# Attention's first span: row maxima from fp32 q and k of four even heads on four row tiles

## What was changed

The units of the first span take q and k from two fp32 tiles that ScalarE copies straight from the PSUM products of Q0 and K0, 16 rows of a head at each multiple of 32 partitions: heads 0, 2, 4, 6, one to a row tile. So the first group becomes the even heads and the second the odd ones. Units of the first span go head by head within a block of 128 queries, over three PSUM pairs. K1, V0 and V1 are projected after units 5, 10 and 13, and VectorE splits Q1 and K1 after units 2 and 7. The sync queue handles the first span's maxima before it stores the parts of heads 8 to 15. In the diff one line, which makes a semaphore, is left out.

```diff
@@ -181,7 +181,8 @@
 
 
     LATENT, Q0, K0, Q1, K1, V0, V1 = range(7)
-    PAIR_OF = (2, 3, 0, 1, 2, 3, 0)
+    PAIR_OF = (2, 3, 2, 3, 3, 3, 3)
+    LAST_IN = [max((o for o in range(job) if PAIR_OF[o] == PAIR_OF[job]), default=None) for job in range(7)]
     QK = (Q0, K0, Q1, K1)
     LEAD = 3
     SPANS = 2 * NG
@@ -199,6 +200,7 @@
 
     BEFORE = [max((o for o in range(max(0, n - 8), n) if BANK[o] == BANK[n]), default=None) for n in range(len(BANK))]
 
+    SPLIT_AT, K1_AT, V_AT = (2, 7), 5, (10, 13)
     SCALE = float(HD) ** -0.5
     LO_ROWS = MAIN + REST + 3
     HI_REST, HI_MAX = 0, REST
@@ -234,7 +236,8 @@
         values = st.sb("values", [P, CB, T])
         sums = st.sb("sums", [P, CB, T])
         ps = [st.ps(f"p{i}", [P, PAIR]) for i in range(4)]
-        psM = ps[0:2]
+        psM = ps[0:3]
+        wide_q, wide_k = values[:, 1, 0:HALF], values[:, 0, :]
         psT = [ps[i][:, n * HALF:(n + 1) * HALF] for i, n in ((2, 0), (2, 1), (3, 0), (0, 0), (0, 1), (1, 0), (1, 1))]
         psO = ps[3][:, HALF:PAIR]
 
@@ -284,6 +288,12 @@
 
         half_of, group_of = (lambda j: j // NG), (lambda j: j % NG)
 
+        heads = lambda g: slice(g, 2 * GH, 2) if g < 2 else slice(g * GH, (g + 1) * GH)
+        head = lambda g, h: 2 * h + g if g < 2 else g * GH + h
+
+        buffer_of = lambda m: psM[m % 3 if m < UNITS else m % 2]
+        unit_of = lambda m: (m % GH, m // GH) if m < UNITS else (m % UNITS // HT, m % HT)
+
         @block.sync
         def _(sp):
             for h in range(2):
@@ -314,7 +324,7 @@
 
                 for first, count in runs:
                     sp.dma_start(tile[at:at + count * HD, :, :],
-                                 qk_parts[which, g * GH:(g + 1) * GH, first:first + count, :, cols]
+                                 qk_parts[which, heads(g), first:first + count, :, cols]
                                  .rearrange("h a d t -> (a d) h t")).then_inc(loaded, 16)
                     at += count * HD
 
@@ -352,10 +362,10 @@
 
             for f in range(CB):
                 nq, nk = both = (2 * f, 2 * f + 1)
+                if f > 0:
+                    max_rows(0)
                 for n, slot in ((nq, 0), (nk, 0), (nk, 2), (nq, 1), (nk, 1)):
                     store_part(n, slot, main_stored[n])
-                if f > 0:
-                    max_rows(0)
                 sp.wait_ge(main_stored[nq], 32)
                 load_q_main(both[0])
                 sp.wait_ge(main_stored[nk], 48)
@@ -384,7 +394,7 @@
                 sp.wait_ge(out_copied, j + 1)
                 g, cols = group_of(j), slice(half_of(j) * HALF, (half_of(j) + 1) * HALF)
                 for h in range(GH):
-                    at = (g % 2) * GH * HD + h * HD
+                    at = head(g, h) % (2 * GH) * HD
                     for tile, first in ((values, 0), (sums, HD)):
                         sp.dma_start(tile[at:at + HD, g // 2, cols], out[j % 2][h * VW + first:h * VW + first + HD, :])\
                             .then_inc(out_moved[j % 2], 16)
@@ -495,28 +505,31 @@
             nc.vector.memset(v[:, :, :, HD:VW], 1.0).then_inc(v_ones_ready, 1)
 
 
-            for n, job in enumerate(QK):
-                left = rest[n % 2]
+            def split(n):
+                job, left = QK[n], rest[n % 2]
                 dve.wait_ge(act_read, job + 1)
-                if n >= 2:
+                if n < 2:
+                    dve.wait_ge(wide_ready, n + 1)
+                else:
                     dve.wait_ge(low_ready, n - 1)
                 nc.vector.tensor_tensor(left, ps[PAIR_OF[job]][:, :], parts[:, n, 0, :], ALU.subtract)\
                     .then_inc(rest_ready, 1)
                 dve.wait_ge(rest_ready, n + 1)
                 nc.vector.tensor_copy(parts[:, n, 1, :], left).then_inc(mid_ready, 1)
+
             dve.wait_ge(maxima_zeroed, 1)
 
             def unit(m):
 
-                j, c = m // UNITS, m % UNITS
-                i = j % 2
+                j, (h, t) = m // UNITS, unit_of(m)
+                i, c = j % 2, h * HT + t
                 dve.wait_ge(scores_ready, m + 1)
-                if c == 0 and j >= 2:
+                if m % UNITS == 0 and j >= 2:
 
                     dve.wait_ge(maxT_ready, j - 1)
-                nc.vector.tensor_reduce(maxima[i][:, c:c + 1], psM[m % 2][:, :], AX.X, ALU.max, negate=True)\
+                nc.vector.tensor_reduce(maxima[i][:, c:c + 1], buffer_of(m)[:, :], AX.X, ALU.max, negate=True)\
                     .then_inc(maxima_read, 1)
-                if c == UNITS - 1:
+                if m % UNITS == UNITS - 1:
                     dve.wait_ge(maxima_read, m + 1)
                     if j >= 2:
 
@@ -538,8 +551,12 @@
                 nc.vector.tensor_tensor(attended[rows, c, cols], values[rows, c, cols], sums[rows, c, cols], ALU.mult)\
                     .then_inc(divided, 1)
 
+            for n in range(2):
+                split(n)
             for m in range(SPANS * UNITS):
                 unit(m)
+                if m in SPLIT_AT:
+                    split(2 + SPLIT_AT.index(m))
             for n in range(2 * CB - 2, 2 * CB):
                 for tile in range(HT):
                     divide(n, tile)
@@ -571,6 +588,10 @@
                     read(job, latent[:, :], ps[PAIR_OF[job]][:, :])
                 elif job in QK:
                     read(job, parts[:, QK.index(job), 0, :], ps[PAIR_OF[job]][:, :])
+                    if job == Q0:
+                        nc.scalar.activation(wide_q, ps[PAIR_OF[job]][:, 0:HALF], ACT.Copy).then_inc(wide_ready, 1)
+                    elif job == K0:
+                        nc.scalar.activation(wide_k, ps[PAIR_OF[job]][:, :], ACT.Copy).then_inc(wide_ready, 1)
                 else:
                     n = job - V0
                     read(job, v[:, HT * n:HT * (n + 1), :, 0:HD],
@@ -626,15 +647,15 @@
 
             def free(job):
 
-                old = job - 4
-                if old >= 0:
+                old = LAST_IN[job]
+                if old is None:
+                    pe.wait_ge(xnT_ready, CB * (PAIR_OF[job] - 1))
+                else:
                     pe.wait_ge(act_read, old + 1)
                     if old in QK:
                         pe.wait_ge(rest_ready, QK.index(old) + 1)
-                elif PAIR_OF[job] >= 2:
-                    pe.wait_ge(xnT_ready, CB * (PAIR_OF[job] - 1))
-                else:
-                    pe.wait_ge(turned_copied, 3)
+                    if old == Q0:
+                        pe.wait_ge(wide_ready, 1)
 
             def project(job, weight, source, blocks, need):
                 free(job)
@@ -658,8 +679,9 @@
             project(Q0, lambda c: wqT[:, c, 0:P], half, CB, normed)
             project_k(K0, 0)
             project(Q1, lambda c: wqT[:, c, P:2 * P], half, CB, normed)
-            project_k(K1, 1)
-            for n, job in enumerate((V0, V1)):
+
+            def project_v(n):
+                job = (V0, V1)[n]
                 free(job)
                 for t in range(HT):
                     last_m = nc.tensor.matmul(ps[PAIR_OF[job]][:, t * D:(t + 1) * D],
@@ -670,15 +692,31 @@
             def unit(m):
 
 
-                j, c = m // UNITS, m % UNITS
-                g, h, t = group_of(j), c // HT, slice(c % HT * P, (c % HT + 1) * P)
-                if c == 0:
+                j, (h, tile) = m // UNITS, unit_of(m)
+                g, t = group_of(j), slice(tile * P, (tile + 1) * P)
+                if m == 0:
+                    pe.wait_ge(turned_copied, 3)
+                    pe.wait_ge(wide_ready, 2)
+                elif m == 2:
+                    pe.wait_ge(act_read, K0 + 1)
+                    pe.wait_ge(rest_ready, QK.index(K0) + 1)
+                elif 2 < m < UNITS:
+                    pe.wait_ge(maxima_read, m - 2)
+                elif m == UNITS:
+                    pe.wait_ge(maxima_read, m)
+                elif m > UNITS:
+                    pe.wait_ge(maxima_read, m - 1)
+                if j == 0:
+                    rows = slice(2 * HD * h, 2 * HD * h + HD)
+                    for cols in KEYS:
+                        mm = nc.tensor.matmul(buffer_of(m)[:, cols], wide_q[rows, t], wide_k[rows, cols], start=True, stop=True)
+                    mm.then_inc(scores_ready, 1)
+                    return
+                if m % UNITS == 0:
                     pe.wait_ge(main_loaded[g], KM_LOADS + QM_LOADS * (half_of(j) + 1))
-                if m >= 2:
-                    pe.wait_ge(maxima_read, m - 1)
-                nc.tensor.matmul(psM[m % 2][:, 0:HALF], q_lo[g][0:MAIN, h, t], k[0:MAIN, g, h, 0:HALF],
+                nc.tensor.matmul(buffer_of(m)[:, 0:HALF], q_lo[g][0:MAIN, h, t], k[0:MAIN, g, h, 0:HALF],
                                  start=True, stop=True)
-                nc.tensor.matmul(psM[m % 2][:, HALF:PAIR], q_hi[MAIN:P, g, h, t], k[MAIN:P, g, h, HALF:T],
+                nc.tensor.matmul(buffer_of(m)[:, HALF:PAIR], q_hi[MAIN:P, g, h, t], k[MAIN:P, g, h, HALF:T],
```

(12 more changed lines are left out.)

## The program it belongs to

```python
q = (x @ wq.T).reshape(b, s, NH, HD).transpose(0, 2, 1, 3)            # NH = 16, HD = 16
k = (x @ wk_a.T @ wk_b.T).reshape(b, s, NH, HD).transpose(0, 2, 1, 3)
v = (x @ wv_a.T @ wv_b.T).reshape(b, s, NH, HD).transpose(0, 2, 1, 3)
...
scores = jnp.einsum('bhqd,bhkd->bhqk', q, k) / np.float32(np.sqrt(HD))
attn = jax.nn.softmax(scores, axis=-1)
out = jnp.einsum('bhqk,bhkd->bhqd', attn, v)
```

## The kernel as it stood

| what | value |
|---|---|
| time, median of 3 runs (range) | 582.15 us (580.64 to 583.3) |
| the profiled execution, its time / span of its slowest core | 582.27 / 580.5 us |
| spans of the 8 cores | 570.3 to 580.5 us |
| TensorE matmul, VectorE, ScalarE, GpSimd busy | 81%, 76%, 65%, 41% |
| granted TensorE clock, 0 to 42 us / 42 to 60 us / 60 to 90 us / 90 to 150 us | 0.96 / 0.50 / 0.73 / 1.00 |
| share of DMA engines busy in the same stretches | 0.66 / 0.78 / 0.62 / 0.24 |

### One profiled run, no edit

One profiled execution on the slowest core, in us unless ns is written; L12 is line 12 of the kernel. 1 busy time (PEld: TensorE's weight loads), 2 busy tenths in 40 slices (PEclk: granted clock), 3 DMA queues, 4 the chain that ended last, 5 costly groups with the idle time before them and its releaser, 6 DMA issues. The chain is left out here.

```text
span 580.5 us, 7030 instructions; the slowest of 8 cores (570.3 to 580.5 us)
## 1 busy us (share of the span) xinstructions
PE 472.0 (81%) x2254; PEld 203.4 (35%) x2268; DVE 441.1 (76%) x529; ACT 374.7 (65%) x746; POOL 238.1 (41%) x231
## 2 busy tenths in 40 slices
PE   2935699999999999879877568788877889795696
PEld 2420022222222222164453334444433455352453
DVE  4639878988989872384465579858999999999553
ACT  1320177778778789604237499959999998884042
POOL 3140100003103000014011567768998999997240
PEclk9985589999999999875766667676888969999769
DMA  8568383031130000000006604423340340000002
GB/s 185 138 182 203 99 213 75 17 73 39 41 74 5 21 19 17 6 0 0 0 1 111 145 2 90 90 6 89 74 91 19 72 91 1 1 2 0 1 0 72
DMA packets 31337, 34.33 MB, mean 59 GB/s; under 512 B 8068, under 2 KB 21621, under 8 KB 31301
## 3 DMA queue, kind: packets, MB, share of 16 engines
q1 hardware_dynamic: 31301, 33.89, 25.9%
HBM read 23.96 MB, written 7.50 MB: 54 GB/s over the span
## 5 line engine op out<-in xcount | busy, mean ns | idle before, releaser
L603 ACT ACTIVATE attn_probs<-attn_p 128x512 f32<-128x512 f32 x256 | 132.5, 624 | 66.4 <-PE attn_p L693 52.2
L517 DVE TENSOR_REDUCE attn_maxima<-attn_p 128x1 f32<-128x1024 f32 x128 | 150.0, 1217 | 26.5 <-PE attn_p L681 24.4
L1125 POOL TENSOR_TENSOR scan_hc<-scan_h,scan_cq 128x512 f32<-128x512 f32 x96 | 121.1, 1273 | 26.0 <-DVE scan_h L1196 19.6
L1505 PE MATMUL scan_in<-const_ident,scan_inT 128*128 128x128 f32 x512 | 92.4, 319 | 44.1 <-DVE scan_h L1196 34.6
L1353 ACT ACTIVATE scan_decay<-scan_dtq,const_a 128x512 f32<-128x512 f32 x128 | 92.0, 719 | 22.2 <-DVE scan_h L1196 14.3
L1505 PEld LDWEIGHTS scan_in<-const_ident,scan_inT 128*128 128x128 f32 x512 | 66.7, 161 | 107.6 <-DVE scan_h L1196 67.9
L1196 DVE TENSOR_TENSOR_SCAN scan_h<-scan_decay,scan_in 128x512 f32<-128x512 f32 x64 | 75.4, 1206 | 6.1 <-PE scan_in L1505 5.6
L1196 DVE TENSOR_TENSOR_SCAN scan_h<-scan_decay,scan_carry,scan_in 128x512 f32<-128x512 f32 x64 | 78.0, 1267 | 0.0
L679 PE MATMUL attn_p<-attn_k,attn_q_lo 64*128 64x512 bf16 x128 | 54.9, 431 | 22.5 <-DVE attn_maxima L517 11.1
L1117 POOL TENSOR_TENSOR scan_inT<-scan_dtxT,scan_bT 128x1024 f32<-128x1024 f32 (+1 forms) x38 | 60.4, 1590 | 25.5 <-ACT scan_dtxT L1331 24.9
L707 PE MATMUL attn_p<-attn_probs,attn_v 128*32 128x512 f32 x512 | 69.0, 611 | 0.9 <-ACT attn_probs L603 0.8
(11 more groups left out here) (187 smaller groups left out, 596.7 us busy)
## 6 DMA issues: line engine op xcount, KB each, us to landing
scan_dtq<-dt_rows SPq DMA_DIRECT2D x32, 256.0 KB, 5.9
qk_parts<-attn_parts SPq DMA_DIRECT2D x16, 256.0 KB
attn_q_lo<-qk_parts SPq DMA_DIRECT2D x24, 128.0 KB, 3.2
attn_q_hi<-qk_parts SPq DMA_DIRECT2D x24, 128.0 KB, 4.0
attn_k<-qk_parts SPq DMA_DIRECT2D x24, 128.0 KB, 6.5
dt_rows<-scan_dt SPq DMA_DIRECT2D x8, 256.0 KB, 2.7
scan_cq<-c_rows SPq DMA_DIRECT2D x8, 256.0 KB, 9.8
const_x<-x SPq DMA_DIRECT2D x2, 512.0 KB, 6.4
```

What stands on the lines that cost most here:

```text
L517: nc.vector.tensor_reduce(maxima[i][:, c:c + 1], psM[m % 2][:, :], AX.X, ALU.max, negate=True)\
L603: nc.scalar.activation(probs[s % 2][:, h, :], psT[BANK[GH * s + h]], ACT.Exp, scale=SCALE)\
L1125: nc.gpsimd.tensor_tensor(hc[n % NHC][:, :], h[:, n % NH, :], cq[:, quad_of(n), span_of(chunk_of(n))], ALU.mult).then_inc(pool_weighed, 1)
L1505: tr = nc.tensor.transpose(bank(psI, n % NI)[:, t * P:(t + 1) * P], inT[:, m % 2, t, member, :, :].rearrange("p s c -> p (s c)"), const.id ...
```

## Expected

TensorE (26 us) and VectorE (24 us) bound the first span: maxima near 57 instead of 61.4 us. Less about 1 us for later stores and loads, plus 1 to 2 from the clock, about 5 us gained: 577 us (571 to 584).

## Timing with the edit

The edit cost 1.9% of the run time.

| | before | after |
|---|---|---|
| time, median (range) | 582.19 us (580.64 to 583.3, 4 runs) | 594.25 us (591.16 to 595.59, 4 runs) |
| ratio of the times, 95% interval | | 1.0189 (1.0161 to 1.0218) |
| profiled execution, time / span of the slowest core | 582.27 / 580.5 us (core 6) | 595.47 / 593.7 us (core 4) |
| attention's last copy begins, that core | 242.07 us | 255.71 us |
| from there to the end of the span | 338.4 us | 338.0 us |

In some executions of any of these kernels the cores of one die run at a lower clock and take longer; the times and ratios leave them out, in the experiments few are then left, and only the trace of the kernel with bf16 units and the old queue order is of such an execution.

The account below looks back on a forecast made before the run.

Parts of the forecast that it names:

- the wait for the shuffled rows: Before the first span's units: this wait goes; Q0's fp32 copy (0.5 us) and projection (3.6) put their start near 29.6 us.
- VectorE needs some 24 us: First span: 16 maxima of 1.14 us plus two splits of 1.2 + 1.6 us, together 24 us.
- TensorE needs 26 us: First span: units 21 us, K1, V0 and V1 5.4 us; maxima end near 57 us, scores start near 64.
- one price of 1.3 us: Each first-span unit: two fp32 products, 0.90 us each alone, partly overlapping on a shared row tile, about 1.3 us.
- the later stores and loads: Stores and loads of heads 8 to 15 come relatively later and may cost span 2's units about 1 us.
- a warmer TensorE: At the first steps, a warmer TensorE may give back 1 to 2 us.
- what happens at the first scores reaches the end: After the first scores attention keeps its order, so most of what they gain should reach the end.
- The way to the other side: First span: no tile overlap or falling clock, 1.8 us a unit, past 64 us; costs 3 us, 585; slower 0.12.

## Looking back

### Why the prediction was wrong

I forecast 577 us (571 to 584), a gain; the kernel took 594.25 us. The main cause is double. The queue's new order makes the maxima of span 1, the second span, wait behind the stores and loads of heads 8 to 15: put alone into the kernel before, it ended attention 8.1 us later, and every core stood 5.0 to 9.1 us at the start of span 1. And the first span's maxima end later, not earlier, since fp32 units and three projections share a TensorE that falls to half clock: units in bf16 brought the maxima forward by 13.1 us, V projected behind the units instead of among them by 6.1. With the stores ahead of the first maxima again and V behind the units, fp32 units kept, attention ended at 242.6 us, as before (242.5; medians of the eight cores), and the ratio to before was 0.9990 (0.9966 to 1.0013).

Point by point:

- That the wait for the shuffled rows goes, and the units start near 29.6 us: right, 29.64 us.
- That VectorE needs some 24 us for the maxima and the two splits: about right, 22 us, but it was not the limit; between 31.65 and 66.4 us it waited 3.94, 6.03 and 2.56 us for TensorE, which makes up the rest.
- That TensorE needs 26 us, 21 for the units and 5.4 for K1, V0 and V1: this step failed. Summed from the rows the sixteen units took 21.1 us (2.00 + 6.04 + 2.00 + 4.91 + 3.81 + 2.38), as estimated, which is luck: I had one price of 1.3 us, and they cost 0.67 us each where three started together at full clock, and 2.0 and 2.5 where they were staggered. The projections took 11.0 (3.48 + 3.78 + 3.78), because I had taken their length from rows at full clock. Two waits for VectorE of 1.29 us came on top, and the last two maxima (2.35 us) after it. The maxima ended at 66.4 us on the slowest core, not 57, and the first scores came at 72.8, not 64.
- That the later stores and loads cost about 1 us, at span 2's units: this step failed too, and by more. I read the queue as done with heads 8 to 15 at 70.4 us, but three more stores and their loads followed until 83.25; and I looked for the first user of the loaded rows and not for what else stands in the same queue behind them. Span 1's maxima are issued after the last of those loads, and before the change they had under 1 us of slack (my estimate: the last load of their rows was issued at 90.73 us and TensorE went on at 93.37 without a wait, while as changed the same load took 1.8 us to let it go on). They were issued at 86.73 us before and at 96.88 as changed, and TensorE stood 5.93 us.
- That a warmer TensorE gives 1 to 2 us back at the first steps: not in this kernel, where the clock was 0.50 from 72 to 82 us and the wait at span 1 brought another slow stretch. With the queue's old order and V behind the units it was real on six of eight cores, and larger: 2.8 us.
- That what happens at the first scores reaches the end: right, as from attention's last copy to the end it took 338.4 us before and 338.0 after; but the 4.4 us lost at the first scores had become 13.6 by that copy, through the wait at span 1 and the slow clock around it.
- The way to the other side that I named, tiles that do not overlap or a clock that falls, so that the maxima end past 64 us: it happened, in its second form, and its 3 us at the first scores were 4.4. It gave only 585 us because it held nothing of the queue.

The overlap of the row tiles itself was real, where the units could start together. Three units took 2.00 us, where six fp32 products at 0.90 us, the rate of the projections at full clock, would take 5.4: a factor of 2.7. The Trainium skill, "TensorE: Matmul & The Clock Gate", section "Part 3: Packing small matmuls — row/col tiling", states 3.07 times for four row tiles, and that matmuls start and end strictly in program order. Here three tiles gave 2.7, and the order can be seen: VectorE began on the first of such three units only when the last had ended, at 31.65 us after 29.64 + 2.00. Once a unit had to wait for its PSUM pair, three took 6.04 us (at a clock of 0.61 from 34 us on) and two 4.91, where three that started together at half clock took 3.81; why the staggered ones are dearer was not tried.

### What to carry to other kernels

When a transfer is moved ahead in a queue that issues in program order, price everything that it pushes back, up to the last one, by the slack that each has; the first user is not enough. A projection put between the units of a chain to fill an engine costs what it costs at the clock of that stretch, so take its length at both levels before putting it there. An earlier start is worth only what the next limit lets through: with bf16 units and the old queue order the maxima were 6.7 us earlier than before and the first scores 3.8, because the maxima now met five large stores in the queue.

### What the runs showed of the hardware

- TensorE lost its full clock while it was never idle in the profile: busy 5.00 of 5.00 us from 34 to 39 us, on fp32 units of 16 rows, at a granted clock of 0.61. Between 42 and 46 us, busy 2.71 of 4.00 us behind a projection on all 128 rows, it was back at 0.92; then 0.50 from 50 to 62 us, where it was busy throughout, with units and both V projections. With bf16 units it fell to 0.50 as well, from 42 to 48 us on core 6, but there it had been busy only 4.57 of the 6 us before. The Trainium skill, "TensorE: Matmul & The Clock Gate", section "Part 1: The HAM clock gate (the "warmup" mystery)", says that the default state is throttled and activity releases the throttle; here a TensorE that the profile shows as busy for all but 1.3 us ran at 1.2 GHz for most of the 28 us from 34 to 62, so the busy share of the profile alone did not tell its clock. What took the clock away was not tried.
- Four stores of maxima took 2.7 us from their first issue to the loads behind them when they had the DMA engines to themselves (67.93 to 70.66), and 5.9 us behind five stores of 256 KB (56.66 to 62.59).
